# A prefix interleaved with the first quarter, output products one group later, and expert blocks that branch on their row count

## The diff under test

Four things change. The groups of the prefix and of the first quarter alternate head by head and share one load of each k and v weight, where they had one each; the prefix has its own transposed x and v. The output product of a group moves behind the next group's k product, and the score product is one matmul of 128 columns for each tile, where it was two of 64; the scan's restart values are scaled by powers of two, and one small VectorE instruction is added for each group. The zero fill of the experts' slots is issued in steps over the merged stage, where it was issued in one go at the start of the first quarter. In the FFN TensorE loads the row counts of the eight experts, and each expert block is written twice, under two conditions: for over 512 rows as before, for up to 512 with columns 320 and 192 and four output tiles (the fifth is replaced by small matmuls that keep the semaphores in step). The other engines keep to 640 columns and five tiles.

```diff
+QH = [(g % 2, g // 2) for g in range(32)] + [(g // 16, g % 16) for g in range(32, NG)]
...
+VU = [(0, 0), (1, 0)]
+VAT = {}
+for _g, (_q, _h) in enumerate(QH):
+    _u = None
+    if _q == 0 and _h % 2 == 1 and _h < 15:
+        _u = (0, _h // 2 + 1)
+    elif _q and _h % 2 == 0 and _h < 14:
+        _u = (_q, _h // 2 + 1)
+    elif 0 < _q < 4 and _h == 14:
+        _u = (_q + 1, 0)
+    if _u:
+        VAT[_g] = _u
+        VU.append(_u)
+VN = {u: i for i, u in enumerate(VU)}
...
+    def x_of(self, q):
+        return self.xT[q % 2] if q else self.xpT
+
+    def v_of(self, q, j):
+        return self.v[j % 2] if q else self.vp[j % 2]
...
+    def pe_o(self, t, g):
+
+        q, h = QH[g]
+        vt = self.v_of(q, h // 2)
+        vc = (h % 2) * 128
+        t.wait_ge(self.v_mask, own(g))
+        t.wait_ge(self.a_sp, 4 * own(g))
+        if own(g) > 1:
+            t.wait_ge(self.a_sq, own(g) - 1)
+        for i in range(4):
+            c = i * 128
+            t.matmul(self.ps[:, 6, c:c + 128], vt[:, i, vc:vc + 128], self.scb[:, c:c + 128],
+                     start=True, stop=False)
+            ins = t.matmul(self.ps[:, 6, c:c + 128], self.Sp[:, c:c + 128],
+                           self.qt[ON[g] % 2][:, c:c + 128], start=False, stop=True)
+        ins.then_inc(self.t_o, 1)
...
     def pe_program(self, t):
         ps = self.ps
-        t.wait_ge(self.v_cst, 3)
-        t.wait_ge(self.d_cst, 32)
+        t.wait_ge(self.v_cst, 1)
         for i in range(3):
             self.pe_ln(t, 0, i, self.xp[i])
-        self.pe_v(t, 0)
+        self.pe_v(t, 0, 0)
         self.pe_k(t, 0)
-        for g in range(NG):
-            q, h = g // 16, g % 16
-            J = g // 2
+        for i in range(4):
+            self.pe_ln(t, 1, i, self.xp[3 + i])
+        self.pe_v(t, 1, 0)
+        for g, (q, h) in enumerate(QH):
             nt = 4 if q else 3
-            vt = self.v[J % 2]
+            vt = self.v_of(q, h // 2)
             vc = (h % 2) * 128
+            nextq = g + 1 < NG and QH[g + 1][0] > 0
             if g + 1 < NG:
                 self.pe_k(t, g + 1)
-            if g > 16:
-                self.pe_ss(t, g - 1)
+            if g and QH[g - 1][0]:
+                self.pe_o(t, g - 1)
 
             t.wait_ge(self.v_kd, g + 1)
             if g:
@@ -474,51 +551,41 @@
                 ins = t.transpose(self.pbf(4)[:, i * 128:(i + 1) * 128],
                                   self.kd[:, i * 128:(i + 1) * 128], self.iden[:, :])
             ins.then_inc(self.t_kT, 1)
+            qt = self.qt[ON[g] % 2]
             if q:
 
                 t.wait_ge(self.v_qt, own(g))
-                if g > 16:
-                    t.wait_ge(self.v_mask, own(g - 1))
+                if own(g) > 1:
+                    t.wait_ge(self.v_mask, own(g) - 1)
                 for i in range(4):
                     c = i * 128
-                    t.matmul(ps[0:64, 3, c:c + 64], self.kd[:, c:c + 64],
-                             self.qt[g % 2][:, c:c + 64], start=True, stop=True)
-                    ins = t.matmul(ps[:, 3, c + 64:c + 128], self.kd[:, c:c + 128],
-                                   self.qt[g % 2][:, c + 64:c + 128], start=True, stop=True)
+                    ins = t.matmul(ps[:, 3, c:c + 128], self.kd[:, c:c + 128],
+                                   qt[:, c:c + 128], start=True, stop=True)
                 ins.then_inc(self.t_sc, 1)
-            if 16 <= g + 1 < NG:
+            if h in (2, 5, 8, 11) and 0 < q < 4:
+                self.pe_ln(t, q + 1, h // 3, self.xb)
+            if q >= 2 and 1 <= h <= 3:
+                self.pe_left(t, q - 1, h, self.take)
+            if nextq:
                 self.pe_q(t, g + 1, 0)
 
             t.wait_ge(self.a_kT, g + 1)
-            t.wait_ge(self.a_v, 2 * J + 2)
+            t.wait_ge(self.a_v, 2 * VN[q, h // 2] + 2)
             if g:
-                t.wait_ge(self.v_T, t_count(g - 1, (4 if g > 16 else 3) - 1))
+                t.wait_ge(self.v_T, TC[g])
             for i in range(nt):
                 ins = t.matmul(ps[:, 5, i * 128:(i + 1) * 128], self.kT[:, i * 128:(i + 1) * 128],
                                vt[:, i, vc:vc + 128], start=True, stop=True)
             ins.then_inc(self.t_u, 1)
-            if 16 <= g + 1 < NG:
+            if nextq:
                 self.pe_q(t, g + 1, 1)
-            if h % 2 == 0 and J + 1 < 40:
-                self.pe_v(t, J + 1)
-            if h in (2, 5, 8, 11) and q < 4:
-                self.pe_ln(t, q + 1, h // 3, self.xb)
+            if g and QH[g - 1][0]:
+                self.pe_ss(t, g - 1)
+            if g in VAT:
+                self.pe_v(t, VAT[g][0], VAT[g][1])
             if h == 0 and q >= 2:
                 self.pe_wo_block(t, q - 1)
-            if q:
-                t.wait_ge(self.v_mask, own(g))
-                t.wait_ge(self.a_sp, 4 * own(g))
-                if g > 16:
-                    t.wait_ge(self.a_sq, own(g - 1))
-                for i in range(4):
-                    c = i * 128
-                    t.matmul(ps[:, 6, c:c + 128], vt[:, i, vc:vc + 128], self.scb[:, c:c + 128],
-                             start=True, stop=False)
-                    ins = t.matmul(ps[:, 6, c:c + 128], self.Sp[:, c:c + 128],
-                                   self.qt[g % 2][:, c:c + 128], start=False, stop=True)
-                ins.then_inc(self.t_o, 1)
-            if q >= 2 and 1 <= h <= 3:
-                self.pe_left(t, q - 1, h, self.take)
+        self.pe_o(t, NG - 1)
         self.pe_ss(t, NG - 1)
         self.pe_wo_block(t, 4)
         self.pe_ffn(t)
...
-        for b, (e, nt, splits) in enumerate(BLOCKS):
-            if 0 < b < NB - 1:
-                t.wait_ge(self.a_xg, 5 * b)
-                t.wait_ge(self.v_xg, 5 * b)
...
+        count = []
+        for b in range(NB):
+            if b == 0:
+                self.pe_hidden(t, b, BLOCKS[b][2])
+
+                t.wait_ge(self.v_flag, 1)
+                count = [t.value_load(self.rows[0:1, e:e + 1]) for e in range(NX)]
+                self.pe_xg(t, 0)
+                self.pe_down(t, b, BLOCKS[b][1])
+            elif b < NB - 1:
+                mark = len(self.free8)
+                with t.If(count[b - 1] > 512):
+                    self.pe_block(t, b, BLOCKS[b][2], 5)
+                del self.free8[mark:]
+                with t.If(count[b - 1] < 513):
+                    self.pe_block(t, b, [(0, CAP // 2), (CAP // 2, 512 - CAP // 2)], 4)
+            else:
+                self.pe_block(t, b, BLOCKS[b][2], BLOCKS[b][1])
+
+    def pe_block(self, t, b, splits, nt):
+        self.pe_hidden(t, b, splits)
+        if b < NX:
+            self.pe_xg(t, b)
+        self.pe_down(t, b, nt)
...
+    def pe_down(self, t, b, rows):
+
+        nt, splits = BLOCKS[b][1], BLOCKS[b][2]
+        t.wait_ge(self.v_g, HN[b, 7, len(splits) - 1])
+        for tt in range(nt):
+            for dg in range(4):
...
+                bk = self.take8(t, ("y", b, tt, dg), freed)
+                if tt >= rows:
+                    c = 24 * b + 16
+                    t.matmul(self.ps[:, bk, 0:8], self.gb[:, 0, tt * 128:(tt + 1) * 128],
+                             self.wr[c % NRING][:, 0:8], start=True, stop=True).then_inc(self.t_y, 1)
+                    continue
...
-        v.tensor_tensor(Gt[:, 0:1], self.ql[:, q % 2, h:h + 1], first[:, 0:1], OP.mult)
-        v.tensor_tensor(Gt[:, 1:nt], end[:, 0:nt - 1], first[:, 1:nt], OP.mult)
+        v.scalar_tensor_tensor(Gt[:, 0:1], self.ql[:, q % 2, h:h + 1], BACK, first[:, 0:1], OP.mult, OP.mult)
+        v.scalar_tensor_tensor(Gt[:, 1:nt], end[:, 0:nt - 1], BACK, first[:, 1:nt], OP.mult, OP.mult)
         v.tensor_copy(self.ql[:, (q + 1) % 2, h:h + 1], end[:, nt - 1:nt]).then_inc(self.v_G, 1)
+        v.wait_ge(self.v_G, g + 1)
+        v.tensor_scalar(self.Gs[:, g % 2, 0:nt], Gt[:, 0:nt], BACK, None, OP.mult)
         if g:
             v.wait_ge(self.t_kT, g)
...
+        v.memset(self.part(self.rst, 0, [[65, 16]]), SMALL)
...
+    def pool_wk(self, p, i):
+
+        if i >= 2:
+            p.wait_ge(self.t_k, 2 * (i - 2) + 2 if i - 2 < 16 else i - 2 + 17)
+        p.dma_start(self.wk[i % 2][:, :], self.wk_t[i % 16, :, :]).then_inc(self.d_wk[i % 2], 16)
...
     def pool_program(self, p):
         self.limit = p.to_reg(SLOTS - 1)
-        for i in range(3):
-            p.dma_start(self.xp[i][:, :], self.x_pre[i * 128:(i + 1) * 128, :]).then_inc(self.d_xp[i], 16)
         p.iota(self.xrow[:, :], [[-1, 128]], channel_multiplier=1,
                allow_small_or_imprecise_dtypes=True).then_inc(self.p_iota, 1)
         p.iota(self.iota8[:, :], [[1, 8]], channel_multiplier=0,
                allow_small_or_imprecise_dtypes=True).then_inc(self.p_iota, 1)
+        for i in range(3):
+            p.dma_start(self.xp[i][:, :], self.x_pre[i * 128:(i + 1) * 128, :]).then_inc(self.d_xp[i], 16)
+        self.pool_wv(p, 0, 0)
+        self.pool_wk(p, 0)
+        for i in range(4):
```

(223 more changed lines are left out.)

234 lines of the change are left out of this document (94 added, 140 removed).

## What the kernel has to compute

```python
x = x + attn(layernorm(x))          # gated linear attention, 16 heads of 128, D = 2048
x = x + ffn(layernorm(x))
# attn, per head: q = silu(x Wq), f = sigmoid(x Wk), log_f = log_sigmoid(f), k = 1 - exp(log_f)
#   S_t = diag(exp(log_f_t)) S_(t-1) + outer(k_t, v_t);  o_t = q_t S_t
#   then rmsnorm(o) Wo
# ffn: scores = softmax(x gate_w); weights, idx = top_k(scores, 2) of 8 experts
#   y = sum over the two experts of weight * w2(silu(w1 x) * (w3 x));  z = the same with ws1, ws3, ws2 (shared)
#   return y + z
```

## The kernel as it stood

| what | value |
|---|---|
| time, median of 3 runs | 2697.24 us |
| time of the profiled execution | 2698.84 us |
| its span, slowest core (all cores 2684.6 to 2697.3) | 2697.3 us |
| TensorE matmul busy | 2440.7 us, 90% |
| VectorE busy | 1055.4 us, 39% |
| ScalarE busy | 713.3 us, 26% |
| GpSimd's DMA queue (software_dynamic) | 295.25 MB, 62.3% of 16 engines' span |
| first Wo block starts (chain of work) | 510.65 us |
| FFN starts (chain of work) | 1448.23 us |

### Profiler output for the unedited kernel

The page is one execution under the profiler, slowest core; times in us unless marked ns, Lnnn a source line. Parts: engine busy times, 40 slices in busy tenths (PEclk is TensorE's granted clock), DMA queues, the critical chain, the costliest instruction groups (busy, mean ns, idle before and its releaser), DMA issues.

```text
span 2697.3 us, 44412 instructions; the slowest of 8 cores (2684.6 to 2697.3 us)
## 1 busy us (share of the span) xinstructions
PE 2440.7 (90%) x16048; PEld 1453.4 (54%) x16048; DVE 1055.4 (39%) x2094; ACT 713.3 (26%) x1354; POOL 341.5 (13%) x571
## 2 busy tenths in 40 slices
PE   4678677988899899989988999999999999999976
PEld 3455444545564555545644447666675676665432
DVE  4555334565654655555553131211211111111356
ACT  2434333234541554234422101111111112111000
POOL 1111011011110211011111101101111011011220
PEclk9889888999999999999989999999999999999988
DMA  6779999667764876568689779697797897989987
GB/s 125 133 133 203 217 221 160 137 188 141 135 116 141 184 123 116 126 169 154 109 166 250 192 213 171 144 177 161 148 186 161 154 179 154 187 164 230 225 290 263
DMA packets 114876, 461.77 MB, mean 171 GB/s; under 512 B 12880, under 2 KB 12896, under 8 KB 104416
## 3 DMA queue, kind: packets, MB, share of 16 engines
q0 software_dynamic: 81248, 295.25, 62.3%
q1 hardware_dynamic: 33408, 163.59, 17.5%
HBM read 611.39 MB, written 109.05 MB: 267 GB/s over the span
## 4 chain that ended last, share of the span: by engine, by line
PE 71%; DMA 13%; DVE 9%; issue 4%; ACT 2%; DVEq 0%; SPq 0%; POOL 0%; ACTq 0%; POOLq 0%
PE ps L573 25%; PE ps L600 13%; PE ps L378 10%; PE ps L386 8%; PE ps L352 5%; DMA wv<-wv_t 5%; PE ps L363 4%; DVE FW L882 3%; DMA out<-acc 3%; DMA out<-y 2%; PE ps L538 1%; DVE Tt L918 1%; DMA xb<-x_own 1%; PE ps L484 1%; DMA gg<-eo,idx 1%
## 5 line engine op out<-in xcount | busy, mean ns | idle before, releaser
L573 PE MATMUL ps<-xg,wr 128*128 128x320 bf16 x4096 | 557.7, 299 | 0.0
L573 PEld LDWEIGHTS ps<-xg,wr 128*128 128x128 bf16 x4096 | 400.8, 98 | 156.9
L352 PE MATMUL ps<-xT,wk 128*128 128x512 bf16 (+1 forms) x1280 | 296.2, 388 | 39.4 <-DVE qt L930 36.3
L378 PE MATMUL ps<-wv,xT 128*128 128x256 bf16 x2432 | 297.5, 287 | 23.2 <-DMA wv<-wv_t 21.2
L378 PEld LDWEIGHTS ps<-wv,xT 128*128 128x128 bf16 x2432 | 248.6, 103 | 73.0 <-issue 26.8
L600 PE MATMUL ps<-wr,gb 128*128 128x512 bf16 x1280 | 277.6, 379 | 1.0 <-DVE gb L1138 1.0
L830 ACT ACTIVATE sil<-ps 128x320 bf16<-128x320 f32 (+1 forms) x160 | 75.0, 469 | 706.3 <-PE ps L573 643.0
L1138 DVE TENSOR_TENSOR gb<-sil,ps 128x320 bf16<-128x320 bf16 x128 | 62.4, 488 | 492.3 <-PE ps L573 492.3
L1281 POOL DMA_DIRECT2D wr<-w_t x240 | 127.4, 544 | 965.4 <-PE ps L573 564.4
L363 PE MATMUL ps<-xT,wq 128*128 128x512 bf16 x1024 | 242.0, 379 | 0.0
L386 PE MATMUL ps<-wo,ob 128*128 128x512 bf16 x1024 | 227.3, 381 | 0.5
(11 more groups left out here) (143 smaller groups left out, 2346.0 us busy)
## 6 DMA issues: line engine op xcount, KB each, us to landing
wr<-w_t POOLq DMA_DIRECT2D x240, 512.0 KB, 21.8
wv<-wv_t POOLq DMA_DIRECT2D x80, 512.0 KB, 9.0
wk<-wk_t POOLq DMA_DIRECT2D x80, 512.0 KB, 9.6
wq<-wq_t POOLq DMA_DIRECT2D x64, 512.0 KB, 7.4
xs<-x2T SPq DMA_DIRECT2D x40, 512.0 KB, 50.1
y1d<-y SPq DMA_DIRECT2D x20, 1024.0 KB, 3.9
xst<-xs SPq DMA_DIRECT2D x40, 512.0 KB, 16.6
eo<-eos SPq DMA_DIRECT2D x40, 512.0 KB, 3.3
```

Source lines behind the costliest of these rows:

```text
L352: ins = t.matmul(self.ps[:, b, 0:w], self.wk[g % 2][:, k * 128:(k + 1) * 128], self.xT[q % 2][:, k, 0:w], start=(k == 0), stop=(k == 15))
L378: ins = t.matmul(self.ps[:, b, (i % 2) * 256:(i % 2 + 1) * 256], self.xT[q % 2][:, k, i * 128:(i + 1) * 128], self.wv[:, k * 256:(k + 1) * ...
L573: ins = t.matmul(ps[:, bk, 0:w], self.wr[c % NRING][:, k * 128:(k + 1) * 128], rhs, start=(k == 0), stop=(k == 15))
```

## Forecast, written ahead of the run

Up to the first Wo block neither TensorE nor VectorE alone was the bound, with DMA share 0.87 to 0.98; expert blocks were bound by TensorE. Sum: 2697 - 100 - 25 - 62 + 25 = 2535 us, range 2475 to 2605.

## Timing with the edit

The kernel now needs 4.0% less time.

The kernel after takes 2590.8 us against 2697.3 us (medians of four runs each): ratio 0.9599, 95% interval 0.9577 to 0.9620, 107 us less. One run of each kernel was in a slower state of the chip; the ratio is taken from the other three, whose medians are 2589.2 and 2697.2 us. The forecast was 2535 us, 162 us less, with a range of 2475 to 2605 us.

The account below looks back on a forecast made before the run.

Parts of the forecast that it names:

- The stage was bound by its DMA queues: Up to the first Wo block: neither TensorE nor VectorE alone binds, DMA share 0.87 to 0.98; 32 dropped loads free 95 us.
- the 100 us: Saving up to the first Wo block, from 510 to about 410 us, by 32 dropped weight loads and independent groups for TensorE.
- the 410 us: Stage up to the first Wo block after the change: TensorE's 375 us plus some 25 us at the start and small waits.
- the 34 us of one wait read as 25 us to be had: Later output product removes most of TensorE's 34 us wait for the scaled state; part returns as VectorE waits: 25 us saved.
- A small block saves 20.8 us: Expert block up to 512 rows: 13.9 us hidden columns plus 6.9 us output tile; three such blocks on slowest core, 62 us.
- 25 us for jumps: Expert stage: one long jump in each of eight blocks and eight register loads, priced by no row, cost 25 us.
- nothing was charged for the tail: Last shared block and output after the experts: the forecast's sum has no term here, a difference of 0.
- the relief of the queues: Up to the first Wo block: dropping 32 weight loads of about 3 us each, within the forecast saving of 100 us.

## Afterwards

### Why the prediction was right in direction and range, and 56 us too low

The main cause of the 107 us is the stage up to the first Wo block, which fell from 511 to 430 us; the branches of the expert blocks gave another 34 us on balance, as the kernel after took 2590.8 us and, with plain blocks of 640 columns, 2625.3. The forecast of 2535 us had the order of the two right, and its range of 2475 to 2605 us holds the result near its upper end.

**The stage was bound by its DMA queues: right, but their relief gave half of the 100 us.** The forecast was that 32 weight loads less would take the stage from 511 us to TensorE's 375 us and some 35 us for the start and waits, 410 us. That the queues were the bound is shown from both sides. In the kernel before, the zero fill alone moved into the prefix brought the first Wo block from 511 to 483 us, with the DMA share at 0.96 to 1.00 from 36 us on. In the kernel after, 32 idle loads put back moved it from 430 to 477 us, with the share at 0.98. Without a merge, but with the fill spread and nearly all of the prefix's reloads left out, it started at 457 us. But with the whole change except the moved output product it started at 462 us, 48 us sooner than before and not 100; the other 32 us came with the output product, which the forecast counted apart. Both terms of the 410 us were off, in opposite directions: TensorE was busy for 341 us, not 375, and not busy for 89, not 35. That the sum is only 20 us short is partly luck.

**What the forecast left out of that stage is that alternating the groups showed no gain before the output product was moved.** Merged, but with the output product still at its group's end, the stage took 462 us, no less than the 457 us without a merge. The two differ in a little more than the order: without the merge 28 loads were left out, not 32, the score product was still two matmuls for each tile, and the queues were still full in the first quarter, at a share of 1.00. With full queues and all loads there, the stage took 483 us unmerged and 477 merged, there with the product moved. With few loads and the product moved behind the next group's k product it took 430. So in this order the steps are about 27 us for the fill, 26 for the loads and 32 for the output product, less 5, and the alternation as such is not seen among them. Without it, though, a weight can't be shared: the unmerged test gave the whole prefix two heads' weights. Half of those 32 us are waits and half are clock: outside the first 36 us TensorE stood idle for 67 us where it had been 81, and the same 2413 matmuls were busy for 328 us where they had taken 345, at a mean granted clock of 0.95 in place of 0.91 (a mean of its two levels, 1.2 and 2.4 GHz). A likely reason for the waits, not tested apart: in the merged stage the state that an own group scales comes from the prefix's group of the same head, just before it, while in the later quarters it is sixteen groups old. Whether the move would have helped the unmerged order was not tried. Of the idle time that is left in the stage, 30 us are waits for the key difference and 11 for the scaled query.

**The failed step: the 34 us of one wait read as 25 us to be had.** The forecast took most of the 34 us that TensorE waits for the scaled state as a saving of the later output product, on top of the shorter stage. Half of that wait, 17 us, stood in the first quarter, inside the stage whose 410 us held only small waits already, so it was counted twice. The other 17 us stood in quarters 2 to 4. There the whole change saved 2 us (864.6 to 862.7), and with the product alone put back these quarters took 857.7 us, 5 us less. The wait changed its name: in these quarters TensorE waited 42.1 us for the scaled state and 3.3 for the key difference with the product at its group's end, and 3.6 and 34.8 with it moved; the wait for the scaled query rose from 18.8 to 27.1. The clock, which rose with the move in the merged stage, fell here: in the second quarter the same 1865 matmuls were busy for 261.5 us at a granted clock of 0.98 with the product at the end, and for 266.9 us at 0.95 with it moved. A wait that the profile charges to one engine is not a saving if the next one in the same loop is nearly as late. With the product alone put back the kernel took 2618.1 us, 27 us more, so the size of 25 us came out, but by luck: it was earned in the merged stage, half of it by the clock, and not on the wait that the forecast named. The rest of the change, with the single score matmul in it, cut TensorE's busy time in the second quarter from 274.5 to 261.5 us and the quarter only from 300.5 to 295.3 us.

**A small block saves 20.8 us, against 25 us for jumps: near.** The slowest core had four small blocks, not three: 4 * 20.8 = 83 us. The expert stage fell by 44 us (865.0 to 820.6), so 39 us were lost where 25 were put. With the same pattern of blocks fixed while building, the stage took 789.1 us, 19 us less for each small block: the two conditions cost 31.5 us, of which 24 are idle time and 8 are busy time, since the same 5825 matmuls ran at a granted clock of 1.00 without the gaps and 0.98 with them. The rest of the 39 us is there without jumps as well, half of it in waits for output buffers. The sizes of the gaps follow the code, in which the two copies of a block stand one behind the other. On core 4 a large block followed by a small one, which jumps over two copies in a row, has gaps of 10.9 and 5.7 us; two large or two small ones in a row, one copy, have 1.4 to 3.3 us; a small block followed by a large one, no copy, has none. The other seven cores have the same order: 5.1 to 9.8 us, 0.6 to 3.4 us (leaving out gaps that end in a wait for an output buffer) and none.

The Trainium skill, "Runtime: NRT & Kernel Launch", section "Instruction fetch mechanics", says that a taken branch to a target outside the pages that are loaded stalls until the target page has been fetched by DMA. The trace agrees: the instruction queue moved 4 packets, 0.07 MB, in the 16 us around the 10.9 us gap, and then, from 1683 to 1844 us, without a jump, one every 13 to 19 us.

**The other failed step: nothing was charged for the tail, which grew by 17 us.** The forecast let a small block lose its fifth output tile at no cost to what follows. The last shared block needs rows that are loaded, one load behind each stored output tile of the last expert block, in one queue. Before, the last of these loads was issued at 2479.3 us, 5.5 us before the expert block ended, loads of this kind landed in at most 8.0 us, and TensorE did not wait. After, on core 4, it was issued at 2364.9 us, 4 us after the expert block ended, because the output buffer ahead of it came free only when an earlier store had landed, after 14.9 us (3.7 to 4.6 us before), and it landed 28.6 us later; TensorE waited 24.8 us. With plain blocks no core had this wait; with the last three blocks small on every core, all eight had it, 29 to 32 us; and in the kernel after just the three cores whose last expert block was small had it, cores 3, 4 and 5, with 8.7, 24.8 and 10.5 us. A likely reason, not tested apart: short blocks press the same weight traffic into less time (a share of 0.87 on core 4's expert stage, 0.85 before), so stores and loads at their end land late. Whether an earlier issue of these loads would remove the wait was not tried.

**The sum of the misses.** Against the forecast, the stage up to the first Wo block was 20 us longer, the quarters 23, the tail 17 and the stretch around the last Wo block 3; the expert stage was 7 us shorter, since the fourth small block gave 21 us and 14 us more were lost. By the forecast's terms instead of by place, the relief of the queues was 52 us short, the output product 2 us over (32 us in the merged stage, 5 of them lost again in the fourth quarter), and 7 us came in the later quarters from the rest of the change; tail, Wo stretch and expert stage are the same in both counts.

### What to carry to other kernels

Read a stage's DMA share beside its engines before you credit an overlap: here the queues were the bound, and half of the gain came with a moved fill and dropped loads in a test that kept the order of the matmuls. A wait named in the profile is a saving only if the next link of the same loop is clearly earlier; where it isn't, the wait gets another name. Before you add what a wait is worth, look in which stage it stands, so that it isn't counted twice. A block that is made shorter also loses the time in which its neighbours' transfers landed, so price the wait behind it, and where two copies of code stand under two conditions, count the copies jumped over in a row.

### What the runs showed of the hardware

- A jump over the code of one expert block (some 740 matmuls with their weight loads) left TensorE idle for 0.6 to 3.4 us on the eight cores (gaps that end in a wait for an output buffer left out), over two in a row for 5.1 to 10.9 us, and the granted clock on core 4 fell to 0.73 in the longest gap and was 0.98 over the expert stage, 1.00 without the jumps.
- The same 2413 matmuls of the merged stage were busy for 345 or 328 us, with the output product at its group's end or moved, at a mean granted clock of 0.91 or 0.95: the clock gave as much as the shorter waits. In the second quarter it went the other way: the same 1865 matmuls took 261.5 us at 0.98 with the product at the end and 266.9 us at 0.95 with it moved.
- A stage whose queues show a share of 0.96 to 1.00 took nearly the same time in either order of the groups: 483 us unmerged with the fill spread, 477 us merged with the idle loads.
